# First channel attention with head pairs on row halves, causal attention normalised block by block, and added TensorE matmuls at stage edges

## The diff under test

In the first stage the stacks hold 48 rows of a head (51 with the maxima) instead of 96, one half of the heads on rows 0 to 47 and the other on rows 64 to 111, so the two heads of a step use different halves of TensorE's rows. The scores have three banks, the transposed ones two, and the two heads of a pair are waited for together. Stacks are loaded by 24 transfers a tile instead of 12. ScalarE instead of VectorE copies the values, VectorE folds gamma into the scaling, and GpSimd adds to x. ScalarE no longer clears keys; GpSimd sets the whole key stacks to ones. In both channel attentions the split of the maxima has one operation fewer. In the causal attention two of the four groups are normalised, and one block transposed, ahead of the loop; the rest is done inside it, at the steps in `Y_NORM` and `Y_TURN`. Matmuls whose result nobody reads (`warm`) are added before or behind four stage ends, ahead of the first scores of the banded channel attention (the later stage that shares the code) and in the mixtures' routing.

```diff
 
+    def warm(self, e, bank, n):
+
+        for _ in range(n):
+            e.matmul(self.bank(bank)[:, 0:D], self.ident_b, self.ones.bitcast(BF16), start=True, stop=True)
+
...
 
-    def score_products(self, e, t, j):
+    def score_products(self, e, t, n):
+        self.score_product(e, t, n)
+        self.score_product(e, t, n + 1)
+
+    def score_product(self, e, t, j):
         s, u, w = self.s, NH8 * t + j, self.width
         q_stack, k_stack = self.stacks[t % N_STACK]
         if u >= 2:
             e.wait_ge(s.maximum, u - 1)
+        if u == 0 and self.band is not None:
+            self.kit.warm(e, 5, 60)
         if j == 0:
             e.wait_ge(self.stack_sem(t), 12 * DMA * (t // N_STACK + 1))
         for h in range(2):
...
-                pr = self.probs[(PER_TILE * t + 2 * quad + g // 2) % 6]
+                at = self.weights_place(g)
+                pr = self.probs[(PER_TILE * t + 2 * quad + at // 2) % 6]
                 lhs = self.vtm[t % N_VT][:, h, g, quad, :] if what == 0 else self.ones_m[:, quad, :]
                 m = e.matmul(out[32 * g:32 * g + 32, what * D + l0:what * D + l0 + w], lhs,
-                             pr[:, g % 2, h * w:(h + 1) * w], start=quad == 0 and h == 0 and what == 0,
+                             pr[:, at % 2, h * w:(h + 1) * w], start=quad == 0 and h == 0 and what == 0,
                              stop=quad == 3 and h == 1, skip_group_check=True, tile_position=(0, 32 * g))
         m.then_inc(s.summed, 1)
 
...
                         AX.X, ALU.max, negate=True).then_inc(s.maximum, 1)
 
     def split_maxima(self, e, t):
-        s, i, n = self.s, t % 2, 5 * t
+        s, i, n = self.s, t % 2, 4 * t
         src, parts, tmp = self.nmax[i], self.nmax_p[i], self.max_tmp
         e.wait_ge(s.maximum, NH8 * (t + 1))
         if t >= 2:
@@ -422,9 +466,7 @@
         e.wait_ge(s.max_split, n + 2)
         e.tensor_copy(parts[:, 1, :], tmp).then_inc(s.max_split, 1)
         e.wait_ge(s.max_split, n + 3)
-        e.tensor_tensor(tmp, tmp, parts[:, 1, :], ALU.subtract).then_inc(s.max_split, 1)
-        e.wait_ge(s.max_split, n + 4)
-        e.tensor_copy(parts[:, 2, :], tmp).then_inc(s.max_split, 1)
+        e.tensor_tensor(parts[:, 2, :], tmp, parts[:, 1, :], ALU.subtract).then_inc(s.max_split, 1)
...
+    def score_bank(self, u):
+        return self.kit.bank((0, 1, 5)[u % 3])
+
+    def turned_bank(self, u):
+        return self.kit.bank(3 + u % 2)
+
+    def head(self, n):
+        return 4 * (0, 2, 1, 3)[n % 4] + n // 4
+
+    def weights_place(self, g):
+        return (0, 2, 1, 3)[g]
+
+    def place(self, j):
+
+        return self.HALF * (j // 8), j % 8
+
+    def score_products(self, e, t, n):
+        s, u = self.s, NH8 * t + n
+        q_stack, k_stack = self.stacks[t % N_STACK]
+        if n == 0:
+            e.wait_ge(self.stack_sem(t), 24 * DMA * (t // N_STACK + 1))
+        if u >= 2:
+            e.wait_ge(s.maximum, u - 1)
+        for h in range(2):
+            for a in range(2):
+                r0, at = self.place(self.head(n + a))
+                own = slice(r0, r0 + self.ROWS)
+                m = e.matmul(self.score_bank(u + a)[:, h * D:(h + 1) * D], q_stack[own, at, h * P:(h + 1) * P],
+                             k_stack[own, at, :], start=True, stop=True, tile_position=(r0, 0))
+                if h == 1:
+                    m.then_inc(s.scores, 1)
+
+    def turned_products(self, e, t, n):
+        s = self.s
+        q_stack, k_stack = self.stacks[t % N_STACK]
+        if n == 0:
+            if t < N_STACK:
+                e.wait_ge(s.ones_set, t + 1)
+            e.wait_ge(self.max_in_sem(t), 2 * DMA * (t // N_STACK + 1))
+        u = NH8 * t + 2 * n
+        if u >= 2:
+            e.wait_ge(s.weights, u)
+        for h in range(2):
+            for a in range(2):
+                r0, at = self.place(self.head(2 * n + a))
+                own = slice(r0, r0 + self.ROWS + 3)
+                m = e.matmul(self.turned_bank(u + a)[:, h * D:(h + 1) * D], k_stack[own, at, h * P:(h + 1) * P],
+                             q_stack[own, at, :], start=True, stop=True, tile_position=(r0, 0))
+                if h == 1:
+                    m.then_inc(s.turned_scores, 1)
+
+    def set_ones(self, e, i):
+
+        e.memset(self.stacks[i][1].bitcast(F32), TWO_ONES).then_inc(self.s.ones_set, 1)
+
+    def stack(self, e, t):
+        s, i = self.s, t % N_STACK
+        for side in range(2):
+            e.wait_ge(self.out_sems(t % 2)[side], DMA * (t // 2 + 1))
+            if t >= N_STACK:
+                e.wait_ge(s.turned_scores, NH8 * (t - N_STACK + 1))
+            elif side == 1:
+                e.wait_ge(s.ones_set, t + 1)
+            for half in range(2):
+                for r, part in enumerate((Q_PART, K_PART)[side]):
+                    r0 = self.HALF * half + HD8 * r
+                    src = self.parts_dram[side, t, part].rearrange("(f j i) d -> f i j d", f=2, i=HD8)[half]
+                    e.dma_start(self.stacks[i][side][r0:r0 + HD8], src).then_inc(self.stack_sem(t), DMA)
+
+    def maxima_in(self, e, t):
+        e.wait_ge(self.max_out_sem(t), DMA * (t // 2 + 1))
+        for half in range(2):
+            r0 = self.HALF * half + self.ROWS
+            src = self.max_dram[t].rearrange("a (f y) -> f a y", f=2)[half]
+            e.dma_start(self.stacks[t % N_STACK][0][r0:r0 + 3].rearrange("a j d -> a (j d)"), src
+                        ).then_inc(self.max_in_sem(t), DMA)
+
+    def gpsimd(self, e):
+        s = self.s
+        for i in range(N_STACK):
+            self.set_ones(e, i)
+        for v in self.vtm:
+            e.memset(v, 0.0).then_inc(s.pool_set, 1)
+        e.memset(self.ones_m, 0.0).then_inc(s.pool_set, 1)
+        e.wait_ge(s.pool_set, N_VT + 1)
+        for i in range(4):
+            e.memset(self.ones_m[:, i, i * HD8:(i + 1) * HD8], 1.0).then_inc(s.pool_set, 1)
+        for g in STEPS:
+            for kind, t, phase in self.table[g]:
+                if kind == "load":
+                    self.load_gpsimd(e, t, phase)
+                elif kind == "close" and phase == 5:
+                    self.finish_gpsimd(e, t)
+
+    def scalar(self, e):
+        self.ln.scalar(e)
+        self.attend_scalar(e)
 
     def values_use(self, t):
...
             else:
                 e.wait_ge(s.summed, 8 * (t - N_VT + 1))
             for i in range(4):
-                m = e.tensor_copy(self.vtm[t % N_VT][:, :, :, i, i * HD8:(i + 1) * HD8], v[:, :, :, i, :])
+                m = e.copy(self.vtm[t % N_VT][:, :, :, i, i * HD8:(i + 1) * HD8], v[:, :, :, i, :])
             m.then_inc(s.side_read, 1)
 
-    def load_scalar(self, e, t, phase):
-        pass
+    def scale(self, e, t):
+        s, recip = self.s, self.recip[t % 2]
+        if t == 0:
+            e.wait_ge(s.loaded, DMA)
+        e.wait_ge(s.norm, 2 * t + 1)
+        e.scalar_tensor_tensor(recip, self.kit.bank(6 + t % 2)[:, 0:D], self.gamma[:, 0:1], recip,
+                               ALU.mult, ALU.mult).then_inc(s.norm, 1)
 
     def close_tensor(self, e, t, phase):
         pass
@@ -694,13 +850,13 @@
     def recip_free(self, e, t):
         e.wait_ge(self.s.x_done, t - 1)
 
+    def finish_gpsimd(self, e, t):
+        x = self.kit.x[:, t, :]
+        e.wait_ge(self.s.norm, 2 * t + 2)
+        e.tensor_tensor(x, x, self.recip[t % 2], ALU.add).then_inc(self.s.x_done, 1)
+
     def finish_vector(self, e, t, phase):
-        s, x = self.s, self.kit.x
-        if t == 0:
-            e.wait_ge(s.loaded, DMA)
-        e.wait_ge(s.norm, 2 * t + 2)
-        e.scalar_tensor_tensor(x[:, t, :], self.recip[t % 2], self.gamma[:, 0:1], x[:, t, :],
-                               ALU.mult, ALU.add).then_inc(s.x_done, 1)
+        s = self.s
         for done in range(max(0, t - 1), t if t < NT - 1 else NT):
...
@@ -937,6 +1093,7 @@
 
     def turn_weights(self, e):
         s, kit = self.s, self.kit
...
 H3, HD3, HALF3 = 16, 128, 64
+Y_NORM = {0: 2, 5: 3, 9: 4}
+Y_TURN = {3: 2, 4: 3, 7: 4, 8: 5, 11: 6, 12: 7}
...
 
+
+    def turn_bank5(self, n):
+        return self.kit.bank(6 + n if n < DC else 5)
+
+    def turn_y(self, e, n):
+        b, c = divmod(n, DC)
+        if n > DC:
+            e.wait_ge(self.s.copies_a, n)
+        for i in range(TPB):
+            t = b * TPB + i
+            if c == 0:
+                self.y_there(e, t)
+            pair = self.turn_bank5(n)[:, i // 2 * 2 * P:(i // 2 + 1) * 2 * P]
+            m = e.transpose(pair.rearrange("p (s i n) -> p i s n", s=2, i=2)[:, i % 2],
+                            self.y[:, i, c * P:(c + 1) * P], self.kit.ident)
+        m.then_inc(self.s.turns, 1)
+
+    def copy_y(self, e, n):
+        b, c = divmod(n, DC)
+        w, shift = self.affine
+        e.wait_ge(self.s.turns, n + 1)
+        e.activation(self.yT[:, c, b * BANK:(b + 1) * BANK], self.turn_bank5(n), ACT.Identity, scale=w[:, c:c + 1],
+                     bias=shift[:, c:c + 1]).then_inc(self.s.copies_a, 1)
+
+
+
```

(114 more changed lines are left out.)

42 lines of the change are left out of this document (18 added, 24 removed).

## What the kernel has to compute

```python
def _L0_xattn_ref(q, k, v, gamma):            # q = layernorm(x), k = v = ctx_2048, each [32, 64, 256]
    N_HEAD = 8
    B, Dq, Lq = q.shape
    h = N_HEAD
    dq = Dq // h
    qh = q.reshape(B, h, dq, Lq)
    kh = k.reshape(B, h, dq, Lk)
    vh = v.reshape(B, h, dv, Lk)
    qk = jnp.einsum('bhdq,bhdl->bhql', qh, kh) * scale
    sm = jax.nn.softmax(qk, axis=-1)
    ret = jnp.einsum('bhql,bhdl->bhdq', sm, vh)
    return gamma * ret.reshape(B, Dv, Lq)
...
def _L1_ffn_ref(hidden_states, wq, ...):
    a = _attention(_layernorm(hidden_states, ln1_w, ln1_b), ...)   # causal, 16 heads of 128, rotary
    h = hidden_states + a
    m = _moe(_layernorm(h, ln2_w, ln2_b), w_gate, we1, be1, we2, be2)
    return h + m
...
x = x + _L0_xattn_ref(_layernorm(x), ctx_2048, ctx_2048, L0_xattn_gamma)
x = x + _L0_ffn_ref(_layernorm(x), ...)
x = x + _L1_xattn_ref(_layernorm(x), ctx_2048, ...)
x = x + _L1_ffn_ref(_layernorm(x), ...)
x = x + _L2_xattn_ref(_layernorm(x), ctx_2048, ..., 64)
x = x + _L2_ffn_ref(_layernorm(x), ...)
x = x + _L3_xattn_ref(_layernorm(x), ctx_2048, ctx_2048)
x = x + _L3_ffn_ref(_layernorm(x), ...)
```

## The kernel as it stood

| | before |
|---|---|
| time, median of 3 runs (lowest to highest) | 2884.96 us (2880.96 to 2886.28) |
| the profiled execution | 2885.08 us, span 2882.2 us |
| mean granted TensorE clock | 0.956 |
| PE busy | 2608.2 us (90%), 19278 matmuls |
| DVE busy | 1970.5 us (68%) |
| ACT busy | 1506.3 us (52%) |
| POOL busy | 1197.8 us (42%) |
| chain that ended last | PE 62%, DVE 23%, ACT 5%, POOL 4%, issue 3%, DMA 3% |

### One profiled run, no edit

The page is one execution under the profiler, slowest core; times in us unless marked ns, Lnnn a source line. Parts: engine busy times, 40 slices in busy tenths (PEclk is TensorE's granted clock), DMA queues, the critical chain, the costliest instruction groups (busy, mean ns, idle before and its releaser), DMA issues.

```text
span 2882.2 us, 51678 instructions
## 1 busy us (share of the span) xinstructions
PE 2608.2 (90%) x19278; PEld 1555.1 (54%) x19278; DVE 1970.5 (68%) x4229; ACT 1506.3 (52%) x2965; POOL 1197.8 (42%) x1361
## 2 busy tenths in 40 slices
PE   5999898899999999879999999796899955799999
PEld 2555456445555455546666666564666632454557
DVE  8888425899999999765656565455677768753221
ACT  3555412599999999846666666422344436321110
POOL 6220003588888888713323232202677754000000
PEclk9999999899999999989999999898899987889999
DMA  5433100265566656440000000101433310020000
GB/s 126 76 71 65 35 0 20 36 116 113 114 115 111 113 114 114 89 143 1 1 1 1 1 1 1 43 1 26 73 66 61 63 57 1 1 86 0 8 8 15
DMA packets 379355, 150.18 MB, mean 52 GB/s; under 512 B 282881, under 2 KB 371009, under 8 KB 379009
## 3 DMA queue, kind: packets, MB, share of 16 engines
q1 hardware_dynamic: 379104, 146.89, 24.4%
HBM read 57.96 MB, written 15.47 MB: 25 GB/s over the span
## 4 chain that ended last, share of the span: by engine, by line
PE 62%; DVE 23%; ACT 5%; POOL 4%; issue 3%; DMA 3%; SPq 1%; POOLq 0%; DVEq 0%; ACTq 0%
PE psum L1093 11%; DVE l_mx L1663 10%; PE psum L1958 8%; PE psum L1114 7%; PE psum L365 6%; PE psum L2003 4%; PE psum L1950 4%; ACT l_probs_i L1731 3%; PE psum L345 3%; PE psum L326 3%; DVE l_nmax L409 2%; PE psum L1991 2%; PE psum L1535 2%; PE psum L1527 2%; POOL l_probs_t L1843 1%
## 5 line engine op out<-in xcount | busy, mean ns | idle before, releaser
L1663 DVE TENSOR_REDUCE l_mx<-psum 128x1 f32<-128x512 f32 x1024 | 630.4, 674 | 4.0 <-PE psum L1527 3.8
L1731 ACT ACTIVATE l_probs_i<-psum,l_mx,l_sqk 128x1024 uint8<-128x1024 f32 x512 | 611.3, 1200 | 27.6 <-PE psum L1535 25.9
L1843 POOL CAST l_probs_t<-l_probs_x 128x2048 bf16<-128x2048 uint8 x256 | 484.0, 1891 | 29.8 <-DMA l_probs_x<-l_probs_i 15.2
L479 ACT ACTIVATE l_probs<-psum 128x512 f32<-128x512 f32 (+1 forms) x512 | 250.6, 541 | 323.3 <-PE psum L345 323.3
L409 DVE TENSOR_REDUCE l_nmax<-psum 128x2 f32<-128x512 f32 (+1 forms) x512 | 293.5, 614 | 78.0 <-PE psum L329 53.8
L1548 PEld LDWEIGHTS psum<-l_v_nat,l_probs_t 128*128 128x128 bf16 x4096 | 241.8, 97 | 185.8 <-POOL l_probs_t L1843 10.5
L1093 PE MATMUL psum<-l_yT,l_up 128*128 128x512 f32 (+2 forms) x640 | 289.2, 600 | 1.0 <-DVE l_yT L888 1.0
L2109 ACT ACTIVATE l_swapped<-psum,l_cols 64x512 f32<-64x512 f32 x256 | 174.8, 683 | 207.6 <-PE psum L1958 204.4
L1548 PE MATMUL psum<-l_v_nat,l_probs_t 128*128 128x16 bf16 x4096 | 245.0, 170 | 7.2 <-POOL l_probs_t L1843 7.1
L2047 DVE SCALAR_TENSOR_TENSOR l_by_cos<-psum,l_cols,l_rope 128x512 f32<-128x512 f32 x128 | 96.1, 751 | 221.6 <-ACT l_swapped L2109 182.6
L2169 POOL TENSOR_TENSOR l_q<-l_by_cos,l_swapped 128x512 f32<-128x512 f32 x64 | 81.2, 1269 | 315.2 <-DVE l_swapped L2049 315.2
(11 more groups left out here) (358 smaller groups left out, 4852.8 us busy)
## 6 DMA issues: line engine op xcount, KB each, us to landing
l_q_stack<-l_parts_dram SPq DMA_DIRECT2D x192, 64.0 KB
l_k_stack<-l_parts_dram SPq DMA_DIRECT2D x192, 64.0 KB
l_probs_x<-l_probs_i SPq DMA_TRANSPOSE x256, 2.7
l_parts_dram<-l_parts0q SPq DMA_DIRECT2D x16, 192.0 KB
l_parts_dram<-l_parts0k SPq DMA_DIRECT2D x16, 192.0 KB, 2.2
l_parts_dram<-l_parts1q SPq DMA_DIRECT2D x16, 192.0 KB, 5.1
l_parts_dram<-l_parts1k SPq DMA_DIRECT2D x16, 192.0 KB
x_res<-x SPq DMA_DIRECT2D x4, 512.0 KB, 5.6
```

The costliest lines, as they stand in the source:

```text
L479: e.activation(self.probs[m % 6][:, a, :], self.kit.bank(3 + u % 3)[:, 0:2 * w], ACT.Exp).then_inc(s.weights, 1)
L1663: e.tensor_reduce(self.mx[:, n % 4, b:b + 1], self.kit.bank(u % MAX_RING), AX.X, ALU.max).then_inc(s.maximum, 1)
L1731: e.activation(self.probs_i[n % RING][:, half * HALF:(half + 1) * HALF], self.kit.bank(3 + 2 * (u % 2), 2), ACT.Exp, bias=self.mx[:, n % 4 ...
L1843: e.tensor_copy(self.probs_t[n % RING].rearrange("p (c two) n -> p c two n", two=2), pairs).then_inc(s.whole, 1)
```

## Timing with the edit

The edit saved 1.5% of the run time.

The changed kernel takes 2842.83 us (median of 4 runs, 2839.81 to 2845.76) where the kernel before took 2885.62 us in the same comparison: a ratio of 0.9854, 95% interval 0.9836 to 0.9871. The profiled execution spans 2838.1 us, 44.1 us less than that of before.

The account below looks back on a forecast made before the run. TensorE was taken to bound the first stage before, VectorE after, at 14.7 us a tile. From 2885 us, 32 (first stage), 3 (causal attention) and 6 (added matmuls) come off: 2844 us, between 2815 and 2870 us 8 times in 10.

Parts of the forecast that it names:

- TensorE as the limit of the first stage before: First stage before the change: TensorE sets the pace, busy 39.33 of 40 us, 16.8 us a tile.
- overlap of at most half of the product time: First stage: score products take 9.9 us a tile, at most half goes; TensorE alone would need about 12 us.
- The next limit: First stage after the change: VectorE, with 13.3 us of work a tile, puts the period at 14.7 us.
- the loop's wait: First stage: exponentials of a pair must end before the next pair's products; counted within the 14.7 us period.
- The 24 transfers of a tile's stack: First stage's start: twelve more transfers before the first scores, set against faster first maxima.
- The start: Start of the first stage: even, twelve more transfers before the first scores but faster first maxima.
- Causal attention: Causal attention: loop starts some 10 us earlier; transposes inside it and VectorE and table-load bursts give back about 7; net 3.
- Added matmuls: Seams between stages: matmuls run in TensorE's idle time, where the granted clock is as low as 0.69; 6 us over all.
- the gain of the first stage: First stage: 2.1 us less a tile over 15 tiles, 32 us.

## Review

### Why the prediction was right in its sum, and where its steps were wrong

The main cause is the pairing: in the first stage the two heads of a step lie on different halves of TensorE's rows and their products run two at a time. Busy time per product fell from 159 to 97 ns, and a tile went from 16.9 us to 15.1 on average. With the pairs put on the same half, and nothing else changed, a tile took 16.0 us, TensorE was busy for 121.9 of 128.2 us again and the kernel was 18 us slower (ratio to the kernel before 0.9916 instead of 0.9854). Even there some products of different pairs met on different halves and overlapped, so 18 of the 43 us are the least that the overlap is worth. The Trainium skill says of this, in "TensorE: Matmul & The Clock Gate", under the mechanism of row and column tiling, that matmuls on different row groups overlap in the array; this case's traces agree, with 0.39 us for four products where it was 0.61 (before, then after):

```profile
150.76 0.61 PE L345 MATMUL psum<-l_q_stack,l_k_stack 99*128 99x256 bf16 x4
```

```profile
151.18 0.39 PE L727 MATMUL psum<-l_q_stack,l_k_stack 51*128 51x256 bf16 x4
```

The forecast was 2844 us, the measured time 2842.8. Step by step:

- TensorE as the limit of the first stage before, and overlap of at most half of the product time: right. The first stage was forecast 32 us shorter and got 28.3; in two other kernels with the same first stage it got 24.3 and 26.0.
- The next limit was said to be VectorE, with 13.3 us of work a tile, which would give 14.7 us. That step failed, though its 13.3 us were measured. In a kernel whose query stacks are issued earlier (next point; 14.5 us a tile) the value copies were given back to VectorE, which then was busy for 55.0 of 58.0 us instead of 53.3 of 58.1, and the period stayed at 14.5 us and the kernel's ratio at 0.982. The limit that the timeline shows is a loop over two PSUM banks: two exponentials (1.08 us), then the next pair's products, which need the banks, 1.63 us in four of eight steps. In one step of the eight the scores wait for VectorE. The forecast named the loop's wait and then took the period from VectorE. The Trainium skill's "TensorEngine Tiling (Array Packing)" says under "PSUM Bottleneck" that copies out of PSUM may become the bottleneck once tiling has made TensorE four times as fast. Here the exponentials, which read those banks, came to set the pace with products only 1.6 times as fast, and by latency: ScalarE was idle for over a third of the time.
- The 24 transfers of a tile's stack were counted at the start only. They also hold the queue for 8.3 to 10.3 of about 15 us in every tile, behind the wait for the maxima, and in many tiles the stack then lands after TensorE wants it. This is the difference between 14.5 and 15.1 us. With the query half issued ahead of the maxima nine of ten tiles took 14.5 us and the kernel was 10 us faster still (2831.1 us).
- The start was called even, and it was 5.9 us shorter (the first reciprocal of the softmax sums at 74.8 us instead of 80.7, and at 74.3 to 76.5 in four other kernels with the same start). Before, VectorE's layer norm ended at 30.5 us, after at 25.0. Before, GpSimd set stacks between its splits (1.83 us a memset), and four of VectorE's normalised tiles (l_y) took 5.08 us beside them, 2.57 without. This view of before, and the l_y after, show it:

```profile
14.82 5.08 DVE L119 TENSOR_SCALAR l_y<-x_res,ln_moments,ln_rstd 128x256 f32<-128x256 f32 x4
...
15.56 1.83 POOL L510 MEMSET l_k_stack<- 3x2048 f32 x1
...
17.45 1.83 POOL L507 MEMSET l_q_stack<- 96x2048 f32 x1
```

```profile
14.35 2.57 DVE L129 TENSOR_SCALAR l_y<-x_res,ln_moments,ln_rstd 128x256 f32<-128x256 f32 x4
```

  That the memsets held VectorE up is read from the coincidence; it wasn't tried. The value copies are not the reason: with them back on VectorE the first reciprocal came at 71.4 us, and at 71.8 without that edit.
- Causal attention: forecast 10 us earlier, 7 given back, net 3. Measured 11.2 earlier (10.4 us from the first normalised tile, l_h, to the first projection where it was 21.6) and 6.1 given back in the loop (577.4 us where it was 571.2), net 5.1. With the old form of this part alone put back both numbers returned. In five other kernels with the new form the whole part took 587.8 to 589.8 us where it was 592.8, so the net is 3.0 to 5.1 us. Right.
- Added matmuls: forecast 6 us. That term failed. They return nothing: without them the ratio to before is 0.9849, with them 0.9854, no difference. The granted clock at the seam ahead of the banded attention is 0.72 with them and 0.59 without, but that seam waits for ScalarE's clearing of key stacks (5.5 us in the chain) and for the DMA of the stacks (8.0 us), as the chain of waits of the changed kernel has it, and the clock doesn't shorten those:

```profile
1965.86 5.49 ACT l_k_stack L526 x3
...
1992.76 7.97 DMA l_k_stack<-l_parts_dram
```

  The 60 added ahead of the first banded scores even stand in the way: without them the scores started some 2 us sooner after the causal attention in the trace.
- Missed: the banded channel attention shares the split of the maxima, in which VectorE cuts the row maxima into three bf16 parts. The forecast counted the dropped operation in the first stage only. In the banded attention TensorE waited for the end of the split in every tile, up to 0.9 us, so one cast of 0.67 us less made its tiles 19.0 instead of 19.75 us and the stage 7 us shorter (7.3 to 9.4 in five other kernels with the shorter split). With five operations again it took 357.3 us, exactly as before.

So the sum was met by errors that cancel: 6 us of the added matmuls came to nothing and 7 us of the banded attention were in no step; the gain of the first stage was put 4 to 8 us too high, that of the causal attention up to 2 us too low. That the total came within 1.2 us of the forecast is luck. Open is the end of the program, behind the banded attention: 4.5 us shorter in the profiled executions (523.4 us where it was 527.9) with unchanged code but for added matmuls, and 521.8 us without those, so they aren't the reason. In the traces of five further kernels it took 522.7 to 525.7 us, so part of the 4.5 us may be chance; the kernel before has one trace.

### What to carry to other kernels

When the full engine gets faster, ask for the latency loops beside it, with their buffers: an engine that is idle for a third of the time can still set the pace through two banks, and 0.4 us more work a tile on a busier one then cost nothing. Count transfers of a queue per period and look at where in the period they are issued; a reordering on the same queue was worth 10 us here. Follow a shared helper into every stage that calls it, and don't count a higher clock as time unless a matmul ends the wait at that place.

### What the hardware showed that was not expected

- Products overlap in twos also across instruction groups: scores and transposed scores of different pairs, 0.01 to 0.04 us apart in start, when they happen to lie on different halves and follow each other.
- Issuing 12 transfers of 32 KB from one queue took 4.1 to 5.5 us (306 ns of issue each by the median), the same per transfer as those of 64 KB before (323 ns): halving the size doubled the queue's time.
- Before the change a cast of 128x32 elements on VectorE took 670 ns in the banded attention, where GpSimd is busy for 29 of 40 us, and 351 ns in the first stage, where it is busy for 8.6 of 40. GpSimd's share alone doesn't explain it: in the first stage of the changed kernel GpSimd is busy for 14.8 of 40 us and the casts take 181 ns. The cause stays open.
